# Wide attention: the join of a chunk moves behind the score pairs of its cycle

### Which function is being tuned?

```python
q = (v @ WQ).reshape(B, S, H, C)
k = (v @ WK).reshape(B, S, H, C)
val = (v @ WV).reshape(B, S, H, C)
scores = jnp.einsum('bshc,bthc->bsth', q, k) * SCALE
A = jax.nn.softmax(scores, axis=2)
u = jnp.einsum('bsth,bthc->bshc', A, val).reshape(B, S, H * C)
return u @ Wout + bout
...
h = h + _L1_attn_ref(_layernorm(h, axis=-1), ...)
```

### What does the change do?

In the items of a cycle, `join` and `joined` of the wide attention are no longer put between the values and the second item of pieces, but behind the last scores of the cycle, where the narrow attentions have them. The operations, their tiles and their shapes stay the same; the slots, handed out in the order of the list, rotate accordingly.

```diff
         for kind, follow, due, now in (("prep", "low", at(cycles, s + LEAD + PREP), 2), ("turn", "place", at(cycles, s + LEAD - 1), 3),
                                        ("join", "joined", at(cycles, s - LAG - JOIN), 3)):
             if due and due[now] and (projected or kind != "prep"):
-                (behind if kind == "join" and (causal or relative) else items).extend([step(kind, due), step(follow, due)])
+                (behind if kind == "join" else items).extend([step(kind, due), step(follow, due)])
         items += pieces[1] if of else []
```

### Where does the old version spend its time?

The page is one execution under the profiler, slowest core; times in us unless marked ns, Lnnn a source line. Parts: engine busy times, 40 slices in busy tenths (PEclk is TensorE's granted clock), DMA queues, the critical chain, the costliest instruction groups (busy, mean ns, idle before and its releaser), DMA issues. The chain is left out here.

```text
span 2923.2 us, 44497 instructions
## 1 busy us (share of the span) xinstructions
PE 2533.6 (87%) x16712; PEld 1451.9 (50%) x16712; DVE 1832.3 (63%) x3648; ACT 1305.6 (45%) x2521; POOL 448.6 (15%) x1172
## 2 busy tenths in 40 slices
PE   5978888888885888866858999999999999999667
PEld 3446656666663444434435555555555555555343
DVE  5555555555554688857765666666666666666444
ACT  2224444444443166653333555555555555555434
POOL 1323333333333122220000000000000000000000
PEclk9999999999997599988986999999999999999879
DMA  2632033311301323100000000000000000000000
GB/s 104 165 51 38 15 52 52 52 23 30 52 1 29 54 30 38 12 26 1 1 9 1 1 1 1 1 1 1 1 1 1 1 1 1 1 1 1 2 18 13
DMA packets 25692, 64.66 MB, mean 22 GB/s; under 512 B 12681, under 2 KB 13771, under 8 KB 20459
## 3 DMA queue, kind: packets, MB, share of 16 engines
q1 hardware_dynamic: 25484, 61.83, 10.8%
HBM read 30.17 MB, written 9.44 MB: 14 GB/s over the span
## 5 line engine op out<-in xcount | busy, mean ns | idle before, releaser
L1235 DVE TENSOR_REDUCE wide_part<-psum 128x1 f32<-128x512 f32 x1024 | 657.3, 683 | 104.8 <-PE psum L1218 99.5
L535 ACT ACTIVATE wide_probs<-psum 128x512 f32<-128x512 f32 x1024 | 528.8, 604 | 399.8 <-PE psum L1230 399.2
L502 PE MATMUL psum<-wide_probs,X 128*64 128x512 f32 x2048 | 495.7, 605 | 0.0
L1062 DVE TENSOR_REDUCE relative_part<-psum 128x1 f32<-128x512 f32 x360 | 233.1, 687 | 120.3 <-PE psum L1034 62.5
L1218 PE MATMUL psum<-XH,wide_QH 64*128 64x512 f32 x1024 | 241.9, 463 | 28.9 <-DVE wide_part L1235 28.2
L502 PEld LDWEIGHTS psum<-wide_probs,X 128*64 128x64 f32 x2048 | 124.2, 136 | 230.4 <-issue 148.7
L633 POOL TENSOR_TENSOR H<-H,wide_scaled 128x256 f32<-128x256 f32 x64 | 47.3, 740 | 1181.7 <-DVE wide_scaled L574 1181.7
L1226 PE MATMUL psum<-wide_QH,XH 64*128 64x512 f32 x512 | 201.2, 393 | 0.0
L1225 PE MATMUL psum<-wide_QH,XH 64*128 64x512 f32 x512 | 201.1, 393 | 0.0
L1230 PE MATMUL psum<-wide_QH,XL 64*128 64x512 f32 x512 | 200.8, 392 | 0.0
L1229 PE MATMUL psum<-wide_QH,XL 64*128 64x512 f32 x512 | 200.7, 392 | 0.0
(11 more groups left out here) (334 smaller groups left out, 5089.7 us busy)
## 6 DMA issues: line engine op xcount, KB each, us to landing
rel_L<-turned SPq DMA_DIRECT2D x32, 512.0 KB, 11.6
turned<-rconst_staged SPq DMA_DIRECT2D x32, 256.0 KB, 2.4
rel_Q<-rel_R SPq DMA_DIRECT2D x48, 128.0 KB, 5.5
rel_K<-rel_R SPq DMA_DIRECT2D x48, 128.0 KB, 6.3
causal_Q<-turned SPq DMA_DIRECT2D x42, 128.0 KB, 5.0
causal_K<-turned SPq DMA_DIRECT2D x18, 128.0 KB, 6.2
embed_ids<-tokens_dram SPq DMA_DIRECT2D x4, 512.0 KB, 6.0
rconst_turn<-rel_turn_dram SPq DMA_DIRECT2D x1, 2048.0 KB, 9.2
```

The lines of the kernel that those rows point to most:

```text
L502: last = nc.tensor.matmul(m.bank(O_BANK)[g * W:(g + 1) * W, seen:], ops.values_of(i.g, i.y * GROUP + r), probs[(i.cycle * GROUP + r) % AHE ...
L535: nc.scalar.activation(probs[n % AHEAD][:, seen:], m.bank(S0 + n % SBANKS)[:, seen:], ACT.Exp).then_inc(exp_done, 1)
L1062: return nc.vector.tensor_reduce(out, bank, axis=AX.X, op=ALU.max)
L1235: ops.maximum = lambda i, r, bank, out: nc.vector.tensor_reduce(out, bank, axis=AX.X, op=ALU.max)
```

### What were the times without the change?

| what | before |
|---|---|
| time, median of 3 runs | 2925.68 us (2923.96 to 2926.65) |
| the profiled execution: its own time | 2925.69 us |
| its span in the profile | 2923.2 us |
| mean granted TensorE clock | 0.946 |
| TensorE busy | 2533.6 us (87%) |
| VectorE busy | 1832.3 us (63%) |
| ScalarE busy | 1305.6 us (45%) |

### Faster or slower?

Change in run time: +0.37%.

The kernel with the change takes 2936.94 us (median of six runs, 2933.12 to 2939.41) against 2926.16 us before (six runs, 2923.06 to 2928.74). The ratio is 1.0037, with a 95% interval of 1.0025 to 1.005: between 7.3 and 14.6 us slower. The profiled execution took 2933.12 us, the fastest of the six, and its span is 2930.3 us.

What follows compares the result with a forecast made beforehand. TensorE was taken to set the pace in the wide attention; 0.13 us at the switch to the join plus 0.11 us of exposed load gave 0.24 us a chunk, 64 times, about 15 us: 2941 us, from 2930 to 2946.

Steps and rivals of the forecast that it cites:

- That TensorE bounds the wide attention: Wide attention: TensorE's operations follow almost without a gap; its waits for VectorE's maxima come to 28.2 us over the stage.
- 0.13 us is lost at the switch from scores to join: Join's new place: two score pairs need 0.61 us until the join, as in causal attention, against 0.48 for two wide pitches.
- the pieces behind the join pay an exposed weight load, 0.11 us: Next cycle's first pieces, now behind the join: 0.50 us with the load exposed, against 0.39 before, 0.11 us more.
- nothing comes back where the join was taken out: Join's old place: pieces there now follow the values, still a switch from full to half rows, so no gain expected.
- The sum: Wide attention on TensorE: 0.24 us a chunk, 64 times, about 15 us slower.
- the two terms: Around the join's new place: about 0.13 us at the switch from scores and 0.11 us for the pieces' exposed load.
- The rival, that waits for VectorE would vanish and the kernel end near 2913 us: TensorE's waits: all 28.2 us go, less 15 us of switches, ending near 2913 us; chance of faster 0.08.
- The opposite worry: Experiments' rival: VectorE's division, ahead of the next cycle's maxima, holds TensorE up; stage 1150 us or more; no chance given.

### Why the prediction held

- **That TensorE bounds the wide attention** held. In a stretch of 1090 us it was busy 1073 us both before and after, at a full granted clock, and its waits for VectorE's maxima stayed at 28.2 and 28.3 us. So what the change adds on TensorE is added to the time.
- **Main cause of the outcome.** The join is full-row work (128 rows), the pieces and scores around its new place are half-row work (64 rows). In the old place it shared one full-row block with the values; in the new place it makes a block of its own, with one more entry and one more exit in every chunk. At the full clock 59 chunks of the wide attention grew from 1080.7 to 1092.1 us, 0.193 us a join. With the join cut to 64 rows (the odd key tiles' part left out), the same move cost nothing (1072.0 us behind the scores against 1073.2 next to the values). With the full join moved to another place beside the values the 59 chunks took 1080.7 us again, 2923.8 us in all beside 2925.25; with the full join between two score items, a block of its own as well, they took 1092.9 us.
- **The step "0.13 us is lost at the switch from scores to join"**, taken from the causal attention, was a little high: it is 0.10 us in the timeline of the change (0.34 us from the last score pair to the join where pieces had followed after 0.24), and also on average over 59 joins (0.33 against 0.23).
- **The step "the pieces behind the join pay an exposed weight load, 0.11 us"** held: the busy time of all pieces rose by 6.5 us, from 241.9 to 248.4, and 6.5 / 64 is 0.10 us a chunk.
- **The step "nothing comes back where the join was taken out"** held: the pieces behind the values take 0.50 us, as they did behind the join.
- **The sum** was 0.24 us a chunk and 15 us in all, a little high, mostly by the switch to the join; the two terms as measured, 0.10 and 0.10, give 0.20, and the stage at the full clock 0.193. Times 64 that is 12.4 us, and the measured medians differ by 10.8 us, with an interval of 7.3 to 14.6 for the ratio's bounds times 2926 us. The whole stage grew by 13.3 us, closer to the forecast, but 1.8 us of that came in a chunk without a join, in which the granted clock rose later, and count for nothing. The last stage, which the change leaves alone, varied by 6 us between the two profiled executions with its granted clock (0.79 and 0.85), so the times of single runs say less than the stage.
- **The rival, that waits for VectorE would vanish and the kernel end near 2913 us**, fell: the regular wait of 0.28 us comes in the cycle after the query projection and is still there. The opposite worry, that VectorE's division would now delay TensorE, didn't come true either, but not because that couldn't happen: with the division alone put behind the scores and the join left in its old place, TensorE waited 34.7 us for it and the kernel took 2974.65 us. In the change the join's slot is next wanted 1.55 us after the division has ended.

The Trainium skill, "TensorEngine Tiling (Array Packing)", section "Key Properties", says that a change of the tiling mode drains TensorE. The trace agrees that a change between 64-row and 128-row work costs, about 0.10 us each; it doesn't show an empty array in between, since the join is recorded at 2019.61 us and the last score products, which start at 2019.28 and take 0.39, end at 2019.67 by the profile, which models the ends of matmuls. A change of columns alone, from the values (128 rows, 64 columns) to the query projection (128 rows, 128 columns), exposes a load too: its first matmul takes 0.50 us and the second follows after 0.34, where score pairs follow each other after 0.23. From the timeline of the kernel before:

```profile
2015.31 1.94 PE L502 MATMUL psum<-wide_probs,X 128*64 128x512 f32 x8
2017.18 0.50 PE L1204 MATMUL psum<-XH,wide_A 128*128 128x512 f32 x1
2017.52 0.40 PE L1205 MATMUL psum<-XL,wide_A 128*128 128x512 f32 x1
```

For the join no such price can be read: it takes 1.04 us until the next operation behind the values, behind the scores and behind the pieces alike, so whatever its first load costs is in all three.

### What carries over to other kernels?

On a TensorE that is never idle, the order of its operations has a price of its own: put blocks that use the same rows of the array side by side, and count entries and exits before moving one. Where the order decides which buffer of a short rotation an operation takes, look at who takes that buffer next; the same late release is free in one order and a stall in every chunk in the other. To judge a change of some tenths of a per cent, measure the stage it acts in between two marks of the trace, since a stage that wasn't touched can vary by as much; and look at the granted clock between the marks, since here the first chunks of the stage varied by 1.8 us in the same way.

### What did the runs show of the hardware that was not expected?

- A 64-row join is hardly quicker in itself (278 ns for one matmul in the old place and 265 in the new, against 281), yet 59 chunks at the full clock take 7.5 us less with it in the old place and 8.7 us less in the new one. In both places the pieces behind it start before its last matmuls; in the new place its first load also starts while the scores run. How much each is worth no run separates. In the run with the half-row join in the change's place, the first of the two pieces starts before the last join matmuls, as the timeline of TensorE shows (L512 the join, L1219 the pieces):

```profile
2011.44 0.49 PE L1219 MATMUL psum<-XH,wide_QH 64*128 64x512 f32 x1
2011.54 0.38 PE L512 MATMUL psum<-wide_C,wide_outT 64*128 64x66 f32 x2
2011.74 0.47 PE L1219 MATMUL psum<-XH,wide_QH 64*128 64x512 f32 x1
```

- A wait of 0.56 us per chunk cost more than itself: with VectorE's division alone put behind the scores, 61 waits of 34.7 us in all came with 50.0 us of stage length. From the last score pair at 2014.73 to the pieces at 2015.68 there are 0.95 us instead of 0.24. The wait counts only from the end of the score products, which take 0.39 us, so 0.15 us of overlap is lost beside it, some 9 us in 61 chunks. The load of the pieces is exposed as well (0.50 us instead of 0.39), which explains some 7 us more.
